# A decoder layer on eight cores: selectors built on the chip, feed-forward weights loaded in nine pieces, and new orders on every engine

## The chip, the cores and the metric

The kernel runs on all 8 cores of one Trainium2 chip; each core works through two of the sixteen sequences and the cores don't talk to each other. The metric is the device time of one launch in microseconds (us), taken from the slowest core. Each core has five engines with queues of their own: PE (TensorE, matmuls), DVE (VectorE), ACT (ScalarE), POOL (GpSimd) and SP (SyncE, which here only issues transfers). They meet through semaphores.

## The reference

One post-norm decoder layer over `x` (16 sequences, 256 tokens, 256 features), with a second input `ctx` of the same shape:

```python
def attention(xq, xkv, causal):                       # 16 heads of 16 features
    s = softmax(mask(q @ k.T * scale, causal))        # scale 1/16 (self), 1/4 (cross)
    return (s @ v) @ w_o
x = layernorm(x + self_attention(x))                  # causal, no biases
x = layernorm(x + cross_attention(x, ctx))            # with biases
x = layernorm(x + (silu(x @ Wg.T) * (x @ Wu.T)) @ Wd.T)   # hidden 768, int weights / 127
```

## The kernel before

**Steps and orders.** The work of one core is cut into named steps, such as `project.sk1.0` (project the keys of sequence 1 for the self stage), `scores.s0.5` (head 5 of the self stage, sequence 0) or `exps.c1.3` (head 3 of the cross stage, sequence 1). The self stages are s0 and s1, the cross stages c0 and c1, one per sequence, and the feed-forward follows. `TABLES` lists by hand, for each engine, the order of its steps; in PE's table a number behind the colon is the PSUM bank that the step writes. Every engine works through its own list in order, and every wait is on a count that follows from these lists. So a step that waits holds up all that stands behind it on that engine.

**One attention stage.** `round` splits a loaded float32 matrix into a high part (ACT) and a low part (DVE or POOL), so that PE can multiply in its fast format in three terms. `project` makes queries and keys with 12 matmuls; ACT drains the high part and DVE the low part. `stack` multiplies them by 0/1 matrices (the tile `select`) so that each head gets a slot of 64 rows, which holds the high parts, the low part and one row for the row maximum. `scores` multiplies queries with keys, and DVE takes the row maxima. `maxima` turns eight heads' maxima on PE, ACT copies them to `max_t`, and SP sends them with a DMA of 8 KB into the free row of `stack_q`: the queries of those heads are then complete and `exps` (the same product, turned, with the maximum subtracted by the product itself) can start. ACT takes the exponentials, POOL clears the upper triangle (self stages), `weigh` multiplies with the values, `normalise`, `turn` and `output` finish the stage, and `stats` and `norm` make the layer norm. There are eight maxima transfers, two to a stage.

**Loads.** SP issues its loads first of all, in the order x0, sq, sk (256 KB each), ident, b_qk, x1, sv, ctx0, ck, ctx1, cv and five more. POOL issues `select` (536 KB) and the causal mask at its start, and the feed-forward weights `gate_up` (1536 KB) and `down_w` (768 KB) in two transfers, ahead of its step `("round", "sv", 0)`. PE first runs 25 matmuls on a zero tile (`WARM_UPS`).

In ACT's list `round.sk.0` stands ahead of `project.sq0.0`; in PE's list `exps.s0.0` stands ahead of the rest of the s0 and s1 scores:

```python
if n % GROUP_HEADS == 0:
    pe.wait_ge(sem["max_sent_%s_%d" % (what, n // GROUP_HEADS)], 16)
```

Of the kernel before, what the change touches and what calls it, by code (L numbers as in the profile page):

```python
# [48 lines left out]
FEED_FORWARD_BEFORE = ("round", "sv", 0)  # L49

WARM_UPS = 25
# [4 lines left out]
        scores.s0.0:1.1:2.2:3.3:4.4:5.5:6.6:7.7:0 stack.sq0.3:1 project.sk1.0:2 project.sq1.0:3
        scores.s0.8:7.9:4.10:5.11:0.12:1 maxima.s0.0:2 stack.sk1.2:6 value.sv.1:7 stack.sq1.2:4.0:3 stack.sk1.1:2
        stack.sq1.1:1 stack.sk1.0:6 scores.s0.13:0 exps.s0.0:7 scores.s0.14:4 exps.s0.1:3.2:2 scores.s0.15:1
        scores.s1.0:5.1:6.2:0 exps.s0.3:7 value.sv.0:3 stack.sk1.3:4 maxima.s0.1:2 stack.sq1.3:5 exps.s0.4:7.5:6.6:1
        scores.s1.3:0.4:3.5:4.6:2 exps.s0.7:5 weigh.s0.0:6 exps.s0.8:7.9:0.10:3 scores.s1.7:5.8:1 exps.s0.11:6  # L60
        weigh.s0.1:2 maxima.s1.0:7 scores.s1.9:4 exps.s0.12:0.13:5.14:3.15:6 scores.s1.10:1.11:2.12:7 weigh.s0.2:0
        scores.s1.13:4.14:3.15:1 exps.s1.0:5.1:6 weigh.s0.3:2 exps.s1.2:7.3:5.4:4.5:0.6:1.7:6 maxima.s1.1:2
        normalise.s0.1:3.0:7 weigh.s1.0:5 turn.s0.1:2.0:1 exps.s1.8:6.9:3.10:0.11:7 weigh.s1.1:4
        exps.s1.12:1.13:6.14:0.15:3 output.s0.0:2.1:1 weigh.s1.2:3.3:7 project.ck0.0:0 normalise.s1.0:2.1:6
        transpose.x1.0:4.1:1 project.ck1.0:3 turn.s1.1:5.0:7 stack.ck0.0:2 project.cq0.0:6 output.s1.1:0 stack.ck0.1:1
        output.s1.0:4 stack.cq0.3:5.0:7.1:3 stack.ck1.0:2 stack.cq0.2:6 scores.c0.0:0.1:5.2:4.3:7 stack.ck1.1:1
        transpose.x1.3:2.2:3 stack.ck0.2:5.3:7 stack.ck1.2:1 scores.c0.4:4.5:3.6:6.7:2 project.cq1.0:0
        scores.c0.8:1.9:4.10:5.11:6.12:7 maxima.c0.0:3 stack.ck1.3:2 value.cv.0:1 stack.cq1.1:0.2:2.0:5
        scores.c0.13:3.14:6.15:4 exps.c0.0:7.1:0.2:2.3:1 value.cv.1:5 maxima.c0.1:3 stack.cq1.3:7 scores.c1.0:4.1:6
        exps.c0.4:2.5:1 scores.c1.2:0.3:3 exps.c0.6:5 weigh.c0.0:7 exps.c0.7:4 scores.c1.4:2 exps.c0.8:3  # L70
        scores.c1.5:5.6:1 exps.c0.9:6.10:7 scores.c1.7:0 exps.c0.11:4 weigh.c0.1:2 exps.c0.12:3.13:6 scores.c1.8:1
        exps.c0.14:7 scores.c1.9:0 maxima.c1.0:4 exps.c0.15:5 scores.c1.10:2.11:3.12:1.13:7 weigh.c0.2:4.3:0
        scores.c1.14:5.15:6 exps.c1.0:2.1:1.2:4.3:7 normalise.c0.0:3.1:0 maxima.c1.1:5 exps.c1.4:6.5:1.6:2.7:4
        turn.c0.0:3.1:5 weigh.c1.0:0 exps.c1.8:7.9:2.10:4.11:3 output.c0.0:1.1:6 weigh.c1.1:5
# [7 lines left out]
        stack.sk0.2 stack.sq0.3 round.sv.0 project.sk1.0 project.sq1.0 maxima.s0.0 round.ctx1.0 round.cv.0 stack.sk1.2
        value.sv.1 stack.sq1.2.0.1 stack.sk1.0 exps.s0.0.1.2.3 round.ck.0 value.sv.0 maxima.s0.1 stack.sq1.3
        exps.s0.5.4.7.6 weigh.s0.0 exps.s0.8.9.10.11 weigh.s0.1 maxima.s1.0 exps.s0.12.14.13.15 round.ctx0.0 exps.s1.0
        weigh.s0.2 exps.s1.1 weigh.s0.3 exps.s1.2.3 maxima.s1.1 exps.s1.6.7.5.4 turn.s0.0 exps.s1.8.10.9 turn.s0.1
        exps.s1.12.15.11.14.13 weigh.s1.1 round.cq.0 weigh.s1.2.0.3 project.ck0.0 transpose.x1.1.0 project.ck1.0
        turn.s1.1.0 stack.ck0.0 project.cq0.0 stack.cq0.3.0 stack.ck0.1 stack.ck1.0 stack.cq0.1 stack.ck1.1
        transpose.x1.2.3 stack.cq0.2 stack.ck1.2 stack.ck0.2.3 project.cq1.0 stack.ck1.3 maxima.c0.0 stack.cq1.1.2.0
        exps.c0.0.2.3.1 maxima.c0.1 stack.cq1.3 exps.c0.4.6.5 weigh.c0.0 exps.c0.7.8.9.10.11 weigh.c0.1 exps.c0.12.14
        maxima.c1.0 exps.c0.15.13 weigh.c0.2.3 exps.c1.1.0.2 maxima.c1.1 exps.c1.3.6.7 turn.c0.0 exps.c1.5.4 turn.c0.1  # L90
        exps.c1.11.9 weigh.c1.0 exps.c1.8.10.12.13.15.14 transpose.x2.1.0 weigh.c1.2.1.3 turn.c1.0 gate.0.1.0
# [4 lines left out]
        round.x0.0 round.sq.0 round.sk.0 project.sq0.0 project.sk0.0 stack.sk0.3.1 scores.s0.0.1.2.6.3.4.7
        project.sk1.0 scores.s0.5.8.9 project.sq1.0 scores.s0.12.11 stack.sk1.1 scores.s0.10.13.14 scores.s1.0.1
        scores.s0.15 scores.s1.2 stack.sk1.3 scores.s1.3.4.6.5.7.8.9.10.11.12.13.15.14 normalise.s0.1.0 output.s0.0.1
        stats.s0.1.0 norm.s0.1.0 normalise.s1.0.1 project.ck0.0 transpose.x1.1.0 project.ck1.0 project.cq0.0
        output.s1.1 stats.s1.1 output.s1.0 stats.s1.0 norm.s1.1.0 scores.c0.1.3.2 transpose.x1.2.3  # L100
        scores.c0.0.4.6.5.7.8 project.cq1.0 scores.c0.10.11.9.12 value.cv.0 scores.c0.13.15.14 value.cv.1
        scores.c1.0.3.1.2.4.6.7.5.8.9.10.12.13.11.14.15 normalise.c0.0.1 output.c0.0 stats.c0.0 output.c0.1 stats.c0.1
        norm.c0.0.1 transpose.x2.1.0 normalise.c1.0.1 gate.0.1.0 output.c1.0 stats.c1.0 output.c1.1 stats.c1.1
        norm.c1.0 up.0.0 norm.c1.1 up.0.1 gate.0.2 transpose.x2.2.3 gate.0.3 up.0.2 split.0.1 gate.0.4 up.0.3.4
        gate.0.5 split.0.3 up.0.5 gate.1.0.1 up.1.0.1 split.0.5 gate.1.2.3 up.1.2.3 split.1.1 gate.1.4.5 up.1.4.5
# [714 lines left out]
```

## Time and profile before

| what | value |
|---|---|
| median of 3 runs | 132.03 us (130.32 to 132.75) |
| the profiled execution | 131.56 us |
| its span on the slowest core (core 1) | 129.7 us |
| spans of the eight cores | 125.6 to 129.7 us |
| PE busy in the span | 115.7 us (89%) |
| DVE, ACT, POOL busy | 88.7, 78.8, 39.9 us |
| moved by DMA | 7.83 MB |

The profile shows the core that took longest. Its span runs from the first to the last instruction; 131.56 - 129.7 = 1.86 us lie outside it. A busy engine is one that has an instruction open; an engine's idle time is put down to whatever released it. The granted clock is given as a share of full speed: 1.00 is 2.4 GHz for PE and 0.50 is 1.2 GHz.

### The profile page before, as it was taken

How to read it: one execution, taken by the hardware profiler on the slowest of the kernel's cores; microseconds unless marked ns; L12 is line 12 of the kernel's file. 1: busy time of each engine (PE TensorE's matmuls, PEld its weight loads, DVE VectorE, ACT ScalarE, POOL GpSimd, SP SyncE). 2: the span in 40 equal slices, each digit the busy share in tenths (PEclk: the TensorE clock that was granted, in tenths of full speed). 3: DMA queues.
4: the chain of work that ended last, by engine and by line, in shares of the span. 5: the costliest groups of instructions: out<-in, count | busy, mean ns of one | idle time of the engine just before them, and what ended most of it. 6: DMA issues, size and time to landing. Idle time of an engine off the chain costs nothing.

```text
span 129.7 us, 2944 instructions; the slowest of 8 cores (125.6 to 129.7 us)
## 1 busy us (share of the span) xinstructions
PE 115.7 (89%) x1065; PEld 95.2 (73%) x1065; DVE 88.7 (68%) x296; ACT 78.8 (61%) x181; POOL 39.9 (31%) x74
## 2 busy tenths in 40 slices
PE   6992999890999899999999999999999899999950
PEld 2462989880898566779998899776765589999840
DVE  0223289971558894069498999799908368999992
ACT  3203655690539896974848749897897830866200
POOL 7000035100084697988117100000003003245331
PEclk9999999998559999999999999999999999999996
DMA  3899993498000000000000000000000000000013
GB/s 111 136 234 263 265 315 123 124 273 334 2 5 3 3 8 3 0 0 8 0 0 3 5 0 3 3 5 3 0 8 0 0 0 5 0 3 0 8 40 121
DMA packets 3839, 7.83 MB, mean 60 GB/s; under 512 B 528, under 2 KB 1744, under 8 KB 3696
## 3 DMA queue, kind: packets, MB, share of 16 engines
q1 hardware_dynamic: 3344, 4.59, 12.8%
q0 software_dynamic: 480, 3.04, 7.6%
q8 instruction: 9, 0.15, 0.5%
q14 instruction: 6, 0.05, 0.1%
HBM read 7.04 MB, written 0.52 MB: 58 GB/s over the span
## 4 chain that ended last, share of the span: by engine, by line
PE 60%; DVE 16%; DMA 13%; ACT 4%; issue 2%; POOL 1%; SPq 1%; POOLq 1%; DVEq 0%
PE psum L364 11%; PE psum L520 9%; DMA probs<-weights_dram 7%; PE psum L484 7%; DMA stack_q<-max_t 6%; PE psum L508 5%; PE psum L422 5%; PE psum L423 4%; PE psum L437 4%; DVE psum L664 4%; PE psum L462 4%; PE psum L493 3%; DVE psum L662 2%; ACT probs L585 2%; PE psum L451 2%
## 5 line engine op out<-in xcount | busy, mean ns | idle before, releaser
L585 ACT ACTIVATE probs<-psum 128x384 f32<-128x384 f32 (+1 forms) x64 | 30.4, 548 | 5.9 <-PE psum L467 4.5
L657 DVE TENSOR_REDUCE neg_max<-psum 128x2 f32<-128x512 f32 x32 | 19.8, 684 | 0.7 <-PE psum L437 0.6
L753 POOL TENSOR_TENSOR rstd_x<-spread_x,half 128x1 f32<-128x1 f32 x8 | 4.7, 587 | 41.8 <-DVE spread_x L709 41.8
L762 POOL TENSOR_SCALAR_AFFINE_SELECT probs<-probs 128x256 f32<-128x256 f32 x32 | 12.3, 407 | 16.9 <-ACT probs L585 16.8
L664 DVE CUSTOM_DVE_ANT_0 psum<-psum,causal 128x256 f32<-128x256 f32 x32 | 14.9, 467 | 0.0
L662 DVE CUSTOM_DVE_ANT_0 psum<-psum,causal 128x128 f32<-128x128 f32 x32 | 10.3, 323 | 5.2 <-PE psum L441 5.0
L571 ACT ACTIVATE stack_q<-psum 128x512 fp32r<-128x512 f32 x16 | 9.0, 602 | 4.7 <-PE psum L423 4.5
L462 PE MATMUL psum<-stack_q,stack_sk 64*128 64x256 f32 x32 | 7.1, 373 | 3.8 <-DMA stack_q<-max_t 3.6
L520 PE MATMUL psum<-turned_x_hi,gate_up 128*128 128x256 f32 x48 | 10.3, 295 | 0.0
L520 PE MATMUL psum<-turned_x_lo,gate_up 128*128 128x256 f32 x48 | 9.6, 282 | 0.0
L364 PE MATMUL psum<-turned_x_hi,w_hi 128*128 128x256 f32 x24 | 7.2, 302 | 2.6 <-DVE w_lo L622 2.6
L422 PE MATMUL psum<-projected_k_hi,select 128*128 128x256 f32 x32 | 9.2, 315 | 0.1
L484 PE MATMUL psum<-probs,values_cv 128*32 128x256 f32 x128 | 8.4, 384 | 0.0
L423 PE MATMUL psum<-projected_k_lo,select 128*128 128x256 f32 x32 | 8.4, 287 | 0.0
L422 PE MATMUL psum<-projected_q_hi,select 128*128 128x256 f32 x32 | 8.3, 292 | 0.0
L369 PE MATMUL psum<-idle 128*128 128x512 bf16 x25 | 7.2, 458 | 1.1 <-DVE idle L612 1.1
L462 PEld LDWEIGHTS psum<-stack_q,stack_sk 64*128 64x128 f32 x32 | 4.4, 199 | 5.0 <-issue 4.4
L508 PE MATMUL psum<-w_whole,o_turned 128*128 128x256 f32 x32 | 8.0, 388 | 0.0
L423 PE MATMUL psum<-projected_q_lo,select 128*128 128x256 f32 x32 | 7.9, 280 | 0.0
L520 PEld LDWEIGHTS psum<-turned_x_hi,gate_up 128*128 128x128 f32 x48 | 7.5, 191 | 0.6 <-issue 0.4
L437 PE MATMUL psum<-stack_ck,stack_q 64*128 64x256 f32 x64 | 7.6, 306 | 0.0
L520 PEld LDWEIGHTS psum<-turned_x_lo,gate_up 128*128 128x128 f32 x48 | 7.5, 191 | 0.0
(126 smaller groups left out, 342.2 us busy)
## 6 DMA issues: line engine op xcount, KB each, us to landing
gate_up<-gate_up_dram POOLq DMA_DIRECT2D x1, 1536.0 KB, 9.1
probs<-weights_dram SPq DMA_DIRECT2D x3, 256.0 KB, 9.1
down_w<-down_dram POOLq DMA_DIRECT2D x1, 768.0 KB, 10.4
select<-selectors_dram POOLq DMA_DIRECT2D x1, 536.0 KB, 9.4
o_un<-x_turned_dram SPq DMA_DIRECT2D x2, 256.0 KB, 6.9
r<-ctx_turned_dram SPq DMA_DIRECT2D x2, 256.0 KB, 8.7
values_cv<-weights_dram SPq DMA_DIRECT2D x2, 256.0 KB, 8.9
w_whole<-weights_dram SPq DMA_DIRECT2D x2, 256.0 KB, 9.9
```

Of the source, the lines that this page charges most:

```text
L364: last = nc.tensor.matmul(dst, l(k), r(k), start=(n == 0), stop=(n == len(terms) - 1))
L422: nc.tensor.matmul(dst, select[:, at_high:at_high + P], high[:, b, t // 4, :], start=True, stop=False)
L423: last = nc.tensor.matmul(dst, select[:, at_low:at_low + P], low[:, b, t // 4, :], start=False, stop=True)
L437: last = nc.tensor.matmul(bank[:, qt * SEQ:(qt + 1) * SEQ], q[rows, t, base + qt * P:base + (qt + 1) * P], k[rows, t, base:base + SEQ], st ...
L462: nc.tensor.matmul(bank[:, 0:SEQ], k[rows, t, base:base + P], q[rows, t, base:base + SEQ], start=True, stop=True)
L484: last = nc.tensor.matmul(bank[c * 32:(c + 1) * 32, first_q:SEQ], v[:, QT * b + kt, 4 * n + c, :], probs[:, probs_slot(("exps", what, 4 * ...
L508: last = nc.tensor.matmul(bank[:, 0:D], o_turned[:, n, k, :], w_whole[:, WHOLE.index(name), k, :], start=(k == 0), stop=(k == DK - 1))
L520: last = nc.tensor.matmul(bank[:, 0:SEQ], gate_up[:, int(kind == "up"), k, n * P:(n + 1) * P], part[:, what, k, :], start=((part, k) == te ...
L585: nc.scalar.activation(probs[:, probs_slot(step), 0:width], bank[:, 0:width], ACT.Exp, scale=CROSS_SCALE if what[0] == "c" else SELF_SCALE ...
L657: nc.vector.tensor_reduce(neg_max[:, par, :, at], bank.rearrange("p (t k) -> p t k", t=QT), AX, ALU.max, negate=True).then_inc(sem["row_ma ...
L662: nc.vector.tensor_tensor_reduce(bank[:, 0:P], bank[:, 0:P], causal[:, P:2 * P], -1.0, -MASKED, ALU.add, ALU.min, accum_out=neg_max[:, par ...
L664: nc.vector.tensor_tensor_reduce(bank[:, P:3 * P], bank[:, P:3 * P], causal[:], -1.0, -MASKED, ALU.add, ALU.min, accum_out=neg_max[:, par, ...
```

## The change

Six things are edited together.

1. **Selectors.** `select` is no longer loaded. POOL clears it with a memset and writes its ones with four `affine_select` instructions. So that this pattern is regular, the columns of the query and key weights are laid out anew on the host (`slots`). PE's stacks wait for a count of five on `selected`.
2. **Feed-forward weights.** `gate_up` comes in six pieces and `down_w` in three, of 256 KB each. They are steps in POOL's list, and six of them wait for a step of the cross stages (`PACE`).
3. **SP's loads** are steps in SP's list. x1 is issued right behind sk; the loads of b_vo, so, x_in, cq and co are issued between the maxima transfers.
4. **Row ranges.** `scores` reads 48 rows of a slot and `exps` 49, where both read 64.
5. **Warm-ups** go from 25 to 19.
6. **All five tables** are new.

The core of the diff, with one line of the tables:

```diff
-FEED_FORWARD_BEFORE = ("round", "sv", 0)
-
-WARM_UPS = 25
+PIECE = 512
+PIECES = {"gate_up": 2 * DK * HIDDEN // PIECE, "down": HK * D // PIECE}
+
+PACE = {("gate_up", 3): ("row_max", ("scores", "c0", 1)), ("gate_up", 4): ("row_max", ("scores", "c0", 6)),
+        ("gate_up", 5): ("row_max", ("scores", "c0", 11)), ("down", 0): ("exps", ("exps", "c0", 3)),
+        ("down", 1): ("exps", ("exps", "c0", 9)), ("down", 2): ("exps", ("exps", "c0", 14))}
+
+WARM_UPS = 19
...
-        project.sq0.0:0 project.sk0.0:1 stack.sq0.1:2.2:3.0:4 stack.sk0.0:5.3:6.1:7.2:0
+        project.sq0.0:0 project.sk0.0:1 project.sk1.0:2 project.sq1.0:3 stack.sq0.0:4 stack.sk0.3:5.0:6.1:7
...
-            for name in ("x0", "sq", "sk"):
-                load(name)
-            sp.dma_start(ident[:], ident_in).then_inc(arrived["ident"], 16)
...
             for step in ORDERS["sp"]:
                 kind, what, n = step
+                if kind == "load":
+                    dst, src = source_of(what)
+                    sp.dma_start(dst, src).then_inc(arrived[what], 16)
...
-                    if what in ("sq0", "sk0"):
-
-                        pe.wait_ge(arrived["select"], 16)
+                    pe.wait_ge(selected, 5)
...
-                    b, rows, t = int(what[1]), slice((n % 2) * SLOT, (n % 2 + 1) * SLOT), n // 2
+                    b, rows, t = int(what[1]), slice((n % 2) * SLOT, (n % 2) * SLOT + MAX_ROW), n // 2
...
+            pool.dma_start(causal[:], mask_in).then_inc(arrived["mask"], 16)
+            nc.gpsimd.memset(select[:].bitcast(f32), 0.0).then_inc(selected, 1)
+            pool.wait_ge(selected, 1)
+            for s in range(2):
+                for copy, first, last in ((0, HD, 3 * HD), (1, 3 * HD, 4 * HD)):
...
+                    nc.gpsimd.affine_select(out=blocks, in_=blocks, compare_op=ALU.not_equal, fill=1.0, base=-s * SLOT,
+                                            pattern=[[-1, FOURTHS], [0, (last - first) // HD], [-FOURTHS, HD]],
+                                            channel_multiplier=1).then_inc(selected, 1)
...
-            pool.dma_start(select[:], selectors).then_inc(arrived["select"], 16)
-            pool.dma_start(causal[:], mask_in).then_inc(arrived["mask"], 16)
...
-                if step == FEED_FORWARD_BEFORE:
-
-                    pool.dma_start(flat(gate_up), w_gate_up).then_inc(arrived["gate_up"], 16)
-                    pool.dma_start(flat(down_w), w_down).then_inc(arrived["down"], 16)
+                if kind == "load":
+
+                    part = slice(n * PIECE, (n + 1) * PIECE)
+                    dst, src = {"gate_up": (flat(gate_up), w_gate_up), "down": (flat(down_w), w_down)}[what]
+                    if (what, n) in PACE:
+                        name, at = PACE[what, n]
+                        pool.wait_ge(sem[name], AFTER[name][at])
+                    pool.dma_start(dst[:, part], src[:, part]).then_inc(arrived[what], 16)
```

**POOL, from its start to the first masks of s0.** `causal` is the mask, `probs` holds the exponentials, and an AFFINE_SELECT on `probs` is the mask of one head. Before:

```order
L727 DMA select<-selectors_dram 128x1072
L728 DMA causal<-mask_dram 128x256
L734 ISA
L734 TENSOR_TENSOR turned_x_lo<-o_un,turned_x_hi 128x512
L734 TENSOR_TENSOR w_lo<-probs,w_hi 128x512
L737 DMA gate_up<-gate_up_dram 128x3072
L738 DMA down_w<-down_dram 128x1536
```

The two large transfers stand ahead of every mask. In the changed kernel the place of the first piece, on the same engine, is this:

```order
L776 AFFINE_SELECT probs<-probs 128x2x128 x12
L757 MEMSET values_cv 128x64x15
L758 MEMSET values_cv 128x64
L776 AFFINE_SELECT probs<-probs 128x2x128 x6
L752 DMA gate_up<-gate_up_dram 128x512
L776 AFFINE_SELECT probs<-probs 128x2x128 x6
L744 TENSOR_TENSOR w_lo<-x,w_hi 128x512
L776 AFFINE_SELECT probs<-probs 128x2x128 x8
L767 TENSOR_TENSOR rstd_x<-spread_x,half 128x1
L752 DMA gate_up<-gate_up_dram 128x512
```

The first piece is issued behind the masks of 18 heads (all of s0 and two of s1), the second when the self stages' layer norms begin; the other seven stand behind that.

**ACT, from its first load to the drains of the first stacks.** `o_un` holds x0 and later x1 as loaded, `probs` holds sq, sk and sv, `turned_x_hi` and `w_hi` are their high parts, and `projected_q_hi` and `projected_k_hi` are the drains of `project`. Before:

```order
L545 CAST turned_x_hi<-o_un 128x512
L545 CAST w_hi<-probs 128x512 x2
L554 ACTIVATE projected_q_hi<-psum 128x512
L554 ACTIVATE projected_k_hi<-psum 128x512
L571 ACTIVATE stack_q<-psum 128x2x256 x3
```

And in the changed kernel:

```order
L547 CAST turned_x_hi<-o_un 128x512
L547 CAST w_hi<-probs 128x512 x2
L547 CAST turned_x_hi<-o_un 128x512
L556 ACTIVATE projected_q_hi<-psum 128x512
L556 ACTIVATE projected_k_hi<-psum 128x512 x2
L547 CAST w_hi<-probs 128x512
L547 CAST turned_ctx_hi<-r 128x512
L556 ACTIVATE projected_q_hi<-psum 128x512
L573 ACTIVATE stack_q<-psum 128x2x256
```

The rounding of x1 now stands ahead of the first drain, and all four projections are drained ahead of the first stack.

## Rows read from the trace of the kernel before

**Rows 1.** The page: the span, PE's busy time, the warm-ups.

```profile
span 129.7 us, 2944 instructions; the slowest of 8 cores (125.6 to 129.7 us)
...
PE 115.7 (89%) x1065; PEld 95.2 (73%) x1065; DVE 88.7 (68%) x296; ACT 78.8 (61%) x181; POOL 39.9 (31%) x74
...
L369 PE MATMUL psum<-idle 128*128 128x512 bf16 x25 | 7.2, 458 | 1.1 <-DVE idle L612 1.1
```

**Rows 2.** Stretches: length, busy PE, PEld, DVE, ACT, POOL; clock, DMA share, GB/s.

```profile
32.59:38.58 5.99, 5.99 (x35) 5.70 (x36) 3.37 (x20) 2.95 (x6) 2.75 (x5) 0.50 0.01 3
7.93:32.59 24.66, 17.91 (x148) 16.44 (x147) 14.24 (x64) 12.02 (x22) 3.61 (x4) 0.98 0.79 241
32.59:124.92 92.33, 90.89 (x894) 75.94 (x894) 70.62 (x222) 64.25 (x156) 32.09 (x58) 0.97 0.01 2
124.92:129.70 4.78, 0.00 (x1) 0.00 (x0) 2.31 (x8) 0.00 (x0) 1.74 (x3) 0.75 0.32 110
```

**Rows 3.** The chain that ended last: start, length, what.

```profile
1.70 9.09 DMA probs<-weights_dram
...
24.72 7.74 DMA stack_q<-max_t
...
60.26 1.43 PE psum L364 x12
```

**Rows 4.** The timeline of PE: start, length, line, in brackets the idle time before.

```profile
12.30 0.35 PE L364 MATMUL psum<-turned_x_hi,w_hi 128*128 128x256 f32 x1 [2.59 <-DVE w_lo L622]
...
32.59 0.59 PE L462 MATMUL psum<-stack_q,stack_sk 64*128 64x256 f32 x2 [3.63 <-DMA stack_q<-max_t]
```

**Rows 5.** DMA issues, core 1: size, and median us from issue to landing.

```profile
gate_up<-gate_up_dram POOLq DMA_DIRECT2D x1, 1536.0 KB, 9.1
...
down_w<-down_dram POOLq DMA_DIRECT2D x1, 768.0 KB, 10.4
select<-selectors_dram POOLq DMA_DIRECT2D x1, 536.0 KB, 9.4
```

**Rows 6.** Stretches of one microsecond around the landing of the maxima.

```profile
31.00:32.00 1.00, 0.00 (x0) 0.00 (x0) 0.00 (x0) 0.00 (x0) 0.00 (x0) 0.87 0.95 368
32.00:33.00 1.00, 0.41 (x4) 0.44 (x5) 0.00 (x0) 0.00 (x0) 0.00 (x0) 0.50 0.14 49
```

**Rows 7.** The timeline of POOL: the issue of gate_up.

```profile
22.11 0.56 POOL L737 DMA_DIRECT2D gate_up<-gate_up_dram  x1
```

**Rows 8.** A later maxima transfer (c0): ACT writes it, PE reads it.

```profile
76.55 0.35 ACT L564 CAST max_t<-psum 8x256 fp32r<-8x256 f32 x1
...
79.05 0.28 PE L462 MATMUL psum<-stack_q,stack_ck 64*128 64x256 f32 x1
```

**Rows 9.** The timeline from 6 to 11 us: ACT and DVE.

```profile
6.15 0.62 ACT L545 CAST w_hi<-probs 128x512 fp32r<-128x512 f32 x1 [1.77 <-DMA probs<-weights_dram]
6.80 0.69 DVE L622 TENSOR_TENSOR w_lo<-probs,w_hi 128x512 fp32r<-128x512 f32 x1 [1.69 <-ACT w_hi L545]
...
10.81 0.62 ACT L545 CAST w_hi<-probs 128x512 fp32r<-128x512 f32 x1 [4.04 <-DMA probs<-weights_dram]
```

**Rows 10.** The loads of x0 and x1: x1's issue on SP, and both landings.

```profile
3.12 1.68 SPq L317 DMA_DIRECT2D o_un<-x_turned_dram  x1
...
DMA to landing us min/median/max: 2.9/6.9/10.8
```

**Rows 11.** The timeline of POOL: a memset, a rounding, three masks.

```profile
0.84 0.90 POOL L724 MEMSET values_sv<- 128x960 f32 x1
...
17.50 1.28 POOL L734 TENSOR_TENSOR turned_x_lo<-o_un,turned_x_hi 128x512 fp32r<-128x512 f32 x1 [14.45 <-ACT turned_x_hi L545]
...
37.34 1.12 POOL L762 TENSOR_SCALAR_AFFINE_SELECT probs<-probs 128x256 f32<-128x256 f32 x3
```

**Rows 12.** Core 4, one stretch near the start; columns as in rows 2.

```profile
12.50:17.50 5.00, 5.00 (x32) 5.00 (x32) 0.89 (x2) 2.29 (x5) 0.00 (x0) 0.66 0.97 286
```

**Rows 13.** Core 1, the stretch in which s0 and s1 overlap.

```profile
40.00:49.00 9.00, 8.18 (x126) 5.78 (x124) 8.42 (x52) 8.42 (x23) 7.00 (x17) 1.00 0.02 5
```

More of the change, by code:

```diff
@@ L54 @@
     "pe": """
-        project.sq0.0:0 project.sk0.0:1 stack.sq0.1:2.2:3.0:4 stack.sk0.0:5.3:6.1:7.2:0
[L56 to L74, printed above, removed]
@@ new lines @@
+        stack.sq0.1:1 stack.sk0.2:0 scores.s0.0:2.1:4.2:3.3:5.4:6.5:7.6:1.7:0 value.sv.0:2 stack.sq1.1:7
+        stack.sq0.3:4.2:0 stack.sq1.2:6.3:1 scores.s0.8:2.9:7.10:3.11:0.12:4.13:5.14:1 maxima.s0.0:6 stack.sk1.0:2
+        stack.sq1.0:5 value.sv.1:6 exps.s0.0:0.1:4.2:2 scores.s0.15:1 scores.s1.0:5 exps.s0.3:7 scores.s1.1:6
+        exps.s0.4:3 stack.sk1.1:2 maxima.s0.1:7 stack.sk1.2:1 scores.s1.2:3.3:5.4:4 exps.s0.5:7.6:2.7:0 weigh.s0.0:6
+        scores.s1.5:1 exps.s0.8:7.9:5 scores.s1.6:2.7:4 exps.s0.10:0.11:6 weigh.s0.1:3 exps.s0.12:1.13:7
@@ new lines @@
+        scores.s1.8:0.9:5 exps.s0.14:2.15:6 maxima.s1.0:4 stack.sk1.3:1 value.cv.0:2 weigh.s0.2:5 scores.s1.10:6.11:4
+        exps.s1.0:0.1:3.2:7.3:1 scores.s1.12:2 weigh.s0.3:5 scores.s1.13:6 exps.s1.4:4.5:3 scores.s1.14:0.15:7
+        exps.s1.6:5.7:2 value.cv.1:1 maxima.s1.1:6 normalise.s0.1:4.0:2 weigh.s1.0:0.1:3 turn.s0.0:5
+        exps.s1.8:7.9:6.10:2.11:4.12:3.13:1.14:0.15:5 output.s0.0:7 turn.s0.1:6 project.ck0.0:1 output.s0.1:0
+        weigh.s1.2:5.3:7 stack.ck0.3:2 normalise.s1.1:6 stack.ck0.1:4 normalise.s1.0:3 transpose.x1.0:1 turn.s1.1:5
@@ L82 @@
[L82 to L91, printed above, removed]
@@ L92 @@
-        turn.c1.1 gate.0.3.2 transpose.x2.2.3 gate.0.4 split.0.0.1 gate.0.5 split.0.2.3 gate.1.0.1 split.0.4.5
-        gate.1.2 split.1.0 gate.1.3 split.1.1 gate.1.4.5 split.1.2.3.4.5
+        round.x0.0 round.sq.0 round.sk.0 round.x1.0 project.sq0.0 project.sk0.0 project.sk1.0 round.sv.0 round.ctx0.0
+        project.sq1.0 stack.sq0.0 round.ctx1.0 stack.sk0.0 stack.sq0.1 stack.sk0.2 round.cv.0 value.sv.0 stack.sq1.1
+        stack.sq0.2.3 stack.sq1.3.2 maxima.s0.0 round.ck.0 stack.sk1.0 stack.sq1.0 value.sv.1 exps.s0.2.3.4.1
@@ L94 @@
 """,
     "dve": """
[L96 to L105, printed above, removed]
@@ L106 @@
-        split.1.3 down.0.1 split.1.5 stats.y0.1 down.0.0 stats.y0.0 down.1.1 norm.y0.1 stats.y1.1 down.1.0 stats.y1.0
-        norm.y0.0 norm.y1.1.0
+        round.x0.0 round.sq.0 round.sk.0 project.sk0.0 project.sq0.0 project.sk1.0 project.sq1.0 stack.sk0.3.1
+        scores.s0.0.5.1.7.4.6.2.3.8.13.11.12.14.9.10.15 scores.s1.0 stack.sk1.1 scores.s1.1.3.4.2.5.6.7.9.8
+        stack.sk1.3 value.cv.0 scores.s1.10.11.12.13.14.15 normalise.s0.0.1 value.cv.1 output.s0.0 stats.s0.0
+        project.ck0.0 output.s0.1 stats.s0.1 norm.s0.0 normalise.s1.1 norm.s0.1 normalise.s1.0 transpose.x1.1.0
@@ L659, in _ @@
                     else:
-                        if (what, n) == ("s0", 0):
+                        if leads("dve", step, [s for s in ORDERS["dve"] if s[0] == "scores"]):
                             dve.wait_ge(arrived["mask"], 16)
```

126 lines of the change are left out of this document (75 added, 51 removed).

## The prediction

> **What bounds the kernel now.** I read the page first: PE is busy for 115.7 of 129.7 us, more than any other engine [rows 1]. So I read PE's idle time next, by stretches [rows 2]. The reader is to see three parts there. From PE's first real matmul at 7.93 us to 32.59 us it is busy for 17.91 of 24.66 us, so 6.75 us are idle. From 32.59 to its last matmul at 124.92 us it is busy for 90.89 of 92.33 us: 1.44 us idle in 92. Then come 4.78 us in which PE has nothing left (layer norm and stores). So the front is where PE loses time, and behind it PE is the bound.
>
> The chain of waits names what it loses it to, and both items are transfers: 9.09 us for a weight (sk) and 7.74 us for the maxima of s0 [rows 3]. PE's own timeline gives the idle time before the two matmuls that followed: 2.59 us and 3.63 us, together 6.22 of the 6.75 us [rows 4].
>
> The second wait costs more than its length. For 5.99 us behind it the granted clock is 0.50, that is 1.2 instead of 2.4 GHz, with PE busy throughout [rows 2]. At the full clock that work would have taken about half, so about 3.0 us more are lost. PE had been idle before the fall; the first wait, of 2.59 us, had no such fall on this core.
>
> Why does a transfer of 8 KB take 7.74 us? It was sent at 24.72 us. `gate_up` had been issued at 22.11 us [rows 7], and landed 9.1 us later, `down_w` right behind it; together 2304 KB [rows 5]. In the microsecond before the maxima landed (32.46 us) the DMA engines were 95% busy, in that microsecond 14% [rows 6]. So the maxima landed as the stream of weights ran out. A later maxima transfer with no such stream is far shorter: ACT starts the copy at 76.55 us and PE reads the result at 79.05 us, so copy, issue, transfer and wait together took 2.50 us [rows 8].
>
> **The change part by part.** *Feed-forward weights.* POOL's order puts the first 256 KB piece behind 18 masks of `exps`, so no byte of these weights can be in flight when the maxima of s0 are sent. That transfer should take 2.1 us (2.50 less most of ACT's 0.35), not 7.74: 5.6 us less, more than PE's whole wait of 3.63 us. What is late next is PE itself: its order has two more stacks and a `value` ahead of `exps.s0.0`, about 2.4 us of work (the 12 matmuls of a `project` or `value` take 1.43 us [rows 3], the four of a stack a third of that). So I take the wait at 0 to 0.5 us, and the 3.0 us of half clock as gone with it.
>
> Here a rule speaks against the reading. The Trainium skill, "DMA: Bandwidth & Descriptors", Queues, rings and completion order, says that each DMA engine takes turns between the queue rows it has work for, packet by packet. By that rule a transfer of 8 KB on SP's queue would not stand behind the whole of POOL's, and cutting POOL's into pieces would change nothing; the 7.74 us above speak against it. Were the maxima slow for a reason of their own, the 3.63 and 3.0 us would stay (a rival below).
>
> *Selectors.* 536 KB less compete with the first loads. Ahead of the landing of x1 (itself counted) stood 1090 KB on SP's queue and 664 KB on POOL's; now it is 1024 and 128 KB, 66%. x1 was issued at 3.12 and landed after 10.8 us, at 13.9 us [rows 10]; from the first issue at 0.81 us that is 13.1 us, and 66% of it puts the landing at 9.4 us. Bounds: 8 us if the engines stay as even as with x0, 11.5 us if they lag as before. POOL pays for the selectors: a memset of 1088 elements against 0.90 us for 960, and four selects. Their pattern is not in the trace; a contiguous one of 256 elements takes 0.37 us [rows 11], so for 64 or 128 elements I bound each by 0.1 and 1.3 us (a rounding of 512) and take 0.4: 1.0 + 1.6 us, from about 1.5 us on. The selectors are ready at 4 to 8 us. The first stack can't come before four projections (below, some 13 us), so this costs nothing; the cover is 5 us or more.
>
> *Start.* PE's first real matmul waits for sq: landed at 6.15 us, then ACT 0.62 and DVE 0.69 us, 7.46 us [rows 9], but the warm-ups ran until 7.93 us. Six fewer at 0.29 us [rows 1] end them 1.7 us sooner, so sq sets the start. With less traffic I put it at 7.3 us (bounds 6.6 and 9). ACT's order made the first wait worse: it stood at sk until 10.81 us, with the drain of a finished projection behind it [rows 9]. Now it stands at x1 as well, before the first drain. But PE has no need of that drain until four projections are made: sk at 9.7 us at the latest, then x1 plus 0.62 us on ACT plus 1.28 us on POOL [rows 11], at 11.3 us. PE makes sq0 until 8.8, sk0 until 11.1, then sk1 and sq1 until 14.2 us. Idle: 1.5 us (bounds 0.5 and 4), where 2.59 us and 0.5 us of small gaps were. Such a gap can cost the clock, too: core 4 shows 0.66 over the 5 us after its first wait [rows 12], which is 1.7 us of work lost; this belongs to the upper end.
>
> *Waits on POOL.* The paced pieces make POOL wait for DVE and ACT in c0. Queued behind them are the four residuals and the layer norm of c0. Both are wanted by `output.c0` and later only, which needs all exponentials of c0, and the last pace is the fourteenth of them: nothing. The first `gate` needs all six pieces, but stands behind most of c1: nothing.
>
> *Later loads.* The loads of cq and b_vo, 512 KB, go out between the two maxima transfers of s0, and x_in and so behind the second; at the 241 GB/s of the front [rows 2] 512 KB take 2.1 us, and the second maxima are due eight heads after the first. I take 0. Seven pieces of the weights come around c0, where three maxima transfers are sent. By 7.74 us for some 2304 KB a piece costs a transfer behind it 0.6 to 0.9 us; two can meet. PE has stacks to do meanwhile. I take 0.5 us in all (bounds 0 and 3).
>
> *Row ranges, table order.* 48 rows in place of 64 leave the matmul count and the columns the same: nothing, and no reason for a gain or a loss. PE's work is the same set of steps, so behind the front PE stays the bound. New orders can open gaps or close the 1.44 us: I take 0.5 us more (bounds -1.4 and 3). The end keeps its 4.78 us: the same steps.
>
> *The sum.* PE's real work: 17.91 + 90.89 = 108.8 us, less 3.0 us of half clock, 105.8 us. New span: 7.3 (start) + 105.8 + 1.5 (front idle) + 0.3 (maxima) + 1.44 + 0.5 (orders) + 0.5 (pieces) + 4.78 = 122.1 us. Outside the span lay 131.56 - 129.7 = 1.86 us: 124.0 us, 7.6 us under the profiled execution (131.56) and 8.1 under the median of the runs (132.03). A measurement of this kernel tells about 2% from no change, here 2.6 us.
>
> **The rivals.** *More is gained.* The sum treats PE's busy time as incompressible. In the stretch from 40 to 49 us PE, DVE and ACT are all above 90% [rows 13], so a matmul there may be open while it waits for a bank, and the overlap of s0 and s1 now comes 6 to 8 us sooner, with two value projections moved forward. The weight loads have 75.94 us where PE has 90.89 us [rows 2]; if a fifth of these 15 us is hidden waiting that better orders remove, 3 us go: 121 us. For it: the new tables move work forward. Against it: 92 us with so little idle time. The Trainium skill, "Trainium Kernel Development and Optimization", Best Practices, holds that weight-load busy time and not matmul busy time tells the distance from the roof; by that rule this rival is likelier than I make it.
>
> *The front gives half back.* x1 late, a fallen clock on the slowest core, or DVE as the bound while it reads 32 heads' scores: DVE is 94% busy in rows 13. With the upper ends of the start (9 us, 4 us idle) less what overlaps, 3 us: 127 us.
>
> *The change doesn't do what it says.* The maxima keep their 7.74 us. Then only the start is better (7.93 + 2.59 against 7.3 + 1.5, about 1.7 us): 130 us.
>
> *Slower.* POOL's pieces meet the maxima of the cross stages. Place: c0.0, c0.1 and c1.0. Price: at most 7.74 - 2.1 = 5.6 us each with a stall of PE, and up to 3.0 us of half clock behind each, 26 us at the extreme; less the 7.6 us won, up to 150 us. It turns the sign once each of the three costs over 2.5 us. For that two or more pieces (512 KB) would have to hold a transfer as long as a third of the stream did; by bytes they cost 1.7 us. I price it at 137 us.
>
> **How the numbers follow.** Forecast 124.0 us (122.3 to 126): 0.58. More gained (119.5 to 122.3): 0.16. Half given back (126 to 129.3): 0.14. Not done, about 130 us: 0.07. Slower: 0.05. The likeliest is the forecast. The range 120.6 to 128 leaves out the two last cases and the ends of the second and third, some 0.2. Under 129.4 us (2% faster) lie 0.88; within 2% 0.07; slower 0.05.
>
> **What would show it.** In the trace of the changed kernel: PE's first real matmul near 7.3 us; four projections in a row with 1 to 2 us idle; the selects over by 8 us; the transfer of s0's first maxima near 2 us and `exps.s0.0` at about 27.8 us instead of 32.59 us (7.3 + 1.5 + the 17.91 us that PE had done by then, and 1.1 us more, as one `value` more and one stack less stand ahead of it); granted clock 1.00 right behind it; PE idle under 6 us between its first real matmul and its last; no wait over 1 us on the maxima of c0 and c1. It is wrong if PE waits for x1 beyond 12 us on most cores, if a maxima transfer of the cross stage takes over 4 us, or if PE's busy time itself changes by more than 2 us from 105.8 us.

## The result, and the profile of the changed kernel

The changed kernel takes **125.24 us** (median of 4 runs, 125.12 to 126.96), the kernel before 131.78 us beside it: ratio **0.9569 [0.944, 0.9699]**. The forecast was 124.0 us, with a range of 120.6 to 128.0. Runs in which one die was disturbed are left out of every ratio and of the table of core figures, while a median with its range is that of all runs of its kernel.

The profiled run took 126.96 us, so it is the longest of the four; 2.56 us of it lie outside the span, 1.86 us in the forecast. Its spans by core show one core apart from the others, with the lowest clock:

```profile
core 4: 120.0 us, clock 0.999
core 5: 124.4 us, clock 0.969
core 6: 119.8 us, clock 0.997
```

The page of core 5: the span, PE's busy time, the granted clock and the DMA share in 40 slices (3.1 us each). They answer to [rows 1].

```profile
span 124.4 us, 2947 instructions; the slowest of 8 cores (119.8 to 124.4 us)
PE 115.0 (92%) x1059; PEld 95.0 (76%) x1059; DVE 88.7 (71%) x296; ACT 79.1 (64%) x181; POOL 45.6 (37%) x85
...
PEclk9997699999999999999999996799999999999998
DMA  1999000005160031030120522332100000000013
```

The half clock at slices 10 to 12 of before is gone. Two falls stand elsewhere, at slices 4 and 5 and at 25 and 26. Stretches of that core: PE's first real matmul to the first exponent matmul of s0, on to PE's end, and the rest; they answer to [rows 2]. Below them stand the two falls (the second also by its three us at half clock alone), and the stretch in which c0 and c1 overlap.

```profile
7.05:28.72 21.67, 19.66 (x157) 18.66 (x157) 13.30 (x62) 12.82 (x24) 7.68 (x6) 0.92 0.25 73
28.72:119.58 90.86, 89.58 (x885) 74.23 (x884) 71.64 (x226) 63.72 (x154) 32.59 (x64) 0.98 0.17 45
119.58:124.40 4.82, 0.00 (x0) 0.00 (x0) 2.28 (x8) 0.00 (x0) 1.20 (x2) 0.91 0.32 109
...
9.20:14.20 5.00, 3.53 (x17) 3.56 (x18) 0.86 (x2) 2.31 (x4) 1.27 (x1) 0.67 0.61 177
...
74.00:79.50 5.50, 5.37 (x46) 3.60 (x50) 5.24 (x9) 3.64 (x9) 1.94 (x3) 0.69 0.40 97
76.00:79.00 3.00, 3.00 (x31) 1.86 (x33) 3.00 (x6) 1.38 (x3) 1.94 (x3) 0.50 0.36 87
...
64.00:79.00 15.00, 14.75 (x132) 12.14 (x132) 15.00 (x26) 11.25 (x23) 4.30 (x7) 0.89 0.29 72
```

Front idle is 2.01 us where it was 6.75. Behind it 1.28 us are idle in 91. Each fall costs some 1.7 us: 5.00 us at 0.67 and 5.50 us at 0.69 lose 1.65 and 1.70. No other core of this run falls behind its first real matmul.

PE's timeline at three places (start, length, line, and in brackets the idle time before) answers to [rows 4]: the first real matmul, `project.sk0`, and the first exponent matmul of s0, which waits for nothing.

```profile
7.05 0.36 PE L369 MATMUL psum<-turned_x_hi,w_hi 128*128 128x256 f32 x1 [0.24 <-DVE w_lo L624]
...
10.67 0.36 PE L369 MATMUL psum<-turned_x_hi,w_hi 128*128 128x256 f32 x1 [2.01 <-DVE w_lo L624]
...
28.72 0.39 PE L464 MATMUL psum<-stack_q,stack_sk 49*128 49x256 f32 x2
```

ACT's timeline: sk and x1 rounded the moment that they land, and the copy of s0's first maxima (answers to [rows 9] and [rows 8]).

```profile
9.18 0.62 ACT L547 CAST w_hi<-probs 128x512 fp32r<-128x512 f32 x1 [3.00 <-DMA probs<-weights_dram]
9.86 0.62 ACT L547 CAST turned_x_hi<-o_un 128x512 fp32r<-128x512 f32 x1
...
26.42 0.36 ACT L566 CAST max_t<-psum 8x256 fp32r<-8x256 f32 x1 [0.47 <-PE psum L453]
```

The copy starts at 26.42 us, and PE reads the result at 28.72 us: 2.3 us at most, where [rows 3] had 7.74 us for the transfer alone. The chain that ended last still holds the load of sk, and no maxima transfer among its longest pieces:

```profile
1.70 7.46 DMA probs<-weights_dram
```

POOL's timeline shows the selectors done by 4.5 us, and the page's DMA issues how soon each piece lands (answers to [rows 11] and [rows 5]).

```profile
2.04 1.02 POOL L726 MEMSET select<- 128x1088 f32 x1
3.29 1.19 POOL L732 TENSOR_SCALAR_AFFINE_SELECT select<-select 128x128 fp32r<-128x128 f32 x4 [0.24 <-POOL select L726]
```
```profile
gate_up<-gate_up_dram POOLq DMA_DIRECT2D x6, 256.0 KB, 3.1
...
down_w<-down_dram POOLq DMA_DIRECT2D x3, 256.0 KB, 2.9
```

### The profile page after: what moved, and what is told of

The parts are those of the page before. It is cut to its first block, busy times and chain, and to the rows that moved or that the text cites. A ratio compares the mean times of both kernels' runs of the same rounds, so it can differ in the third digit from the quotient of the medians.

```text
span 124.4 us, 2947 instructions; the slowest of 8 cores (119.8 to 124.4 us)
## 1 busy us (share of the span) xinstructions
PE 115.0 (92%) x1059; PEld 95.0 (76%) x1059; DVE 88.7 (71%) x296; ACT 79.1 (64%) x181; POOL 45.6 (37%) x85
## 4 chain that ended last, share of the span: by engine, by line
PE 56%; DVE 26%; DMA 6%; ACT 4%; issue 4%; POOL 1%; SPq 1%; POOLq 1%; DVEq 0%
PE psum L369 12%; PE psum L486 10%; DMA probs<-weights_dram 6%; PE psum L424 5%; PE psum L425 5%; PE psum L510 4%; PE psum L464 4%; DVE psum L666 4%; DVE neg_max L659 4%; PE psum L439 4%; ACT probs L587 3%; DVE hidden L695 3%; DVE psum L664 3%; DVE gated L686 2%; PE psum L495 2%
## 5 line engine op out<-in xcount | busy, mean ns | idle before, releaser
L595 ACT COPY o_un<-psum 128x256 f32<-128x256 f32 x16 | 5.9, 374 | 8.0 <-PE psum L486 7.9
L369 PE MATMUL psum<-turned_x_hi,w_hi 128*128 128x256 f32 x24 | 7.7, 322 | 2.3 <-DVE w_lo L624 2.3
L486 PE MATMUL psum<-probs,values_cv 128*32 128x256 f32 x128 | 9.3, 419 | 0.1
L439 PE MATMUL psum<-stack_ck,stack_q 48*128 48x256 f32 x64 | 8.4, 319 | 0.0
L369 PEld LDWEIGHTS psum<-turned_x_hi,w_hi 128*128 128x128 f32 x24 | 5.3, 220 | 2.9 <-DVE w_lo L624 2.9
L369 PE MATMUL psum<-turned_x_hi,w_lo 128*128 128x256 f32 x24 | 7.5, 311 | 0.0
L439 PEld LDWEIGHTS psum<-stack_ck,stack_q 48*128 48x128 f32 x64 | 6.5, 202 | 1.2 <-DVE neg_max L659 0.4
```

What stands on the lines that cost most here:

```text
L369: last = nc.tensor.matmul(dst, l(k), r(k), start=(n == 0), stop=(n == len(terms) - 1))
L439: last = nc.tensor.matmul(bank[:, qt * SEQ:(qt + 1) * SEQ], q[rows, t, base + qt * P:base + (qt + 1) * P], k[rows, t, base:base + SEQ], st ...
L486: last = nc.tensor.matmul(bank[c * 32:(c + 1) * 32, first_q:SEQ], v[:, QT * b + kt, 4 * n + c, :], probs[:, probs_slot(("exps", what, 4 * ...
```

## The experiments

The time is that of the slowest of eight cores, so two figures are worked out from the spans listed with each run: the median of all its cores, and the mean over the runs of the slowest core. Lowest clock is the lowest mean clock of any core in any run.

| kernel | ratio to before | median core, us | slowest core, us | lowest clock |
|---|---|---|---|---|
| before (11 runs beside e8) | 1 | 126.8 | 128.8 | |
| selectors alone (e12) | 0.9951 [0.9903, 0.9998] | 126.2 | 127.9 | 0.955 |
| weights late alone (e1) | 0.9841 [0.9782, 0.9899] | 123.2 | 126.7 | 0.976 |
| both (e8) | 0.9564 [0.9497, 0.9632] | 122.6 | 123.2 | 0.988 |
| the whole change | 0.9569 [0.944, 0.9699] | 120.9 | 123.6 | 0.963 |
| the same again (e11) | 0.9608 [0.9525, 0.969] | 121.4 | 123.7 | 0.970 |
| change, 64 rows (e5) | 0.9492 [0.9386, 0.9598] | 120.6 | 122.0 | 0.975 |
| 64 rows, mask late (e9) | 0.9498 [0.9431, 0.9565] | 120.7 | 122.2 | 0.986 |

The theory after the first result: the weights in front of the maxima and the traffic at the start explain the gain. The rivals: the DMA queues share by turns, so that the weights were not the cause; and the new orders brought it. The chips differ between runs, so each ratio is taken against runs of the kernel before on the same chip.

**Weights late, alone (e1).** The kernel before, with the two transfers issued behind another rounding:

```diff
-FEED_FORWARD_BEFORE = ("round", "sv", 0)
+FEED_FORWARD_BEFORE = ("round", "cq", 0)
```


> The kernel before with one number changed: the two feed-forward transfers are issued ahead of the rounding of cq (at 56 us in the trace of before) and not at 22 us. Theory (the weights in front of s0's maxima cost 3.6 us of wait and 3.0 us of half clock): the first maxima land within 2.5 us, PE's wait on them and the fall of the clock behind it are gone, the time falls by 5 to 6.5 us, to 125.2 to 126.8. Rival (the new orders or the selectors bring the gain): less than 2 us, above 129.5. Rival (the maxima are slow for a reason of their own): the transfer stays near 7.7 us and the time at 131.5.

Measured: 128.87 us (128.25 to 130.71), so the expectation was missed. No core waits for maxima, and the median core gains 3.6 us; the slowest gains 2.1. In the profiled run that is core 2, which waits for sk (first fence: PE's timeline) and then works at the lower clock (second: 13 to 18 us, clock 0.66).

```profile
13.53 0.36 PE L364 MATMUL psum<-turned_x_hi,w_hi 128*128 128x256 f32 x1 [3.98 <-DVE w_lo L622]
```
```profile
13.00:18.00 5.00, 4.47 (x25) 4.50 (x26) 1.68 (x3) 1.84 (x4) 0.00 (x0) 0.66 0.97 248
```

**Weights in front again (e2).** The changed kernel, its nine pieces replaced by two whole transfers behind `round.ctx1`:

```diff
-exps.s1.1.3 load.gate_up.0 exps.s1.7 ... load.down.2
+exps.s1.1.3 exps.s1.7 ...
+                if step == ("round", "ctx1", 0):
+                    pool.dma_start(flat(gate_up), w_gate_up).then_inc(arrived["gate_up"], 16)
+                    pool.dma_start(flat(down_w), w_down).then_inc(arrived["down"], 16)
```


> The changed kernel with the feed-forward weights again in two transfers, issued behind the rounding of ctx1, some 3 to 5 us ahead of s0's first maxima. Theory: the maxima land only as the 2304 KB run out, 6 to 8 us after they are sent; PE waits 2 to 4 us and then runs some 5 us at half clock; the time rises by 3.5 to 6.5 us, to 129 to 131.5. Rival (new orders and selectors bring the gain): 125 to 126.5. By the rule that the queues take turns packet by packet the maxima would land in 2 to 3 us and the time stay below 126.

Measured: 135.28 us (134.99 to 136.34), ratio 1.0368 [1.0292, 1.0443]: the wait comes back, and costs more than in the kernel before. On core 0, the slowest of the profiled run (PE's timeline, then a stretch), PE waits 5.40 us, and then the clock stays at 0.50 for 13.48 us, not 5.99 as in [rows 2].

```profile
33.67 0.59 PE L464 MATMUL psum<-stack_q,stack_sk 49*128 49x256 f32 x2 [5.40 <-DMA stack_q<-max_t]
```
```profile
33.67:47.15 13.48, 13.48 (x103) 10.76 (x104) 8.13 (x45) 8.34 (x20) 6.22 (x16) 0.50 0.30 87
```

Not every core fares so. Core 6 waits 5.6 us and falls no longer than a core of the kernel before (its wait, and its clock in 40 slices of 3.2 us):

```profile
PE psum L464 <- DMA stack_q<-max_t: 5.6, 1, 5.6
PEclk9999999998559999999999999999999999999996
```

On five of the eight cores the half clock ends 12 to 15 us behind the first exponent matmul, on the other three 4 to 6 us behind it. That the weights delay the maxima is settled by this run. What kept the clock down is tried with e7.

**More traffic at the start (e3).** The changed kernel, two pieces of `gate_up` issued first of all:

```diff
+            for n in range(2):
+                pool.dma_start(flat(gate_up)[:, n * PIECE:(n + 1) * PIECE], ...).then_inc(arrived["gate_up"], 16)
```


> The changed kernel with two of the six gate_up pieces (512 KB, about what the selectors were) issued by POOL at its very start, ahead of the mask. If the traffic of the selectors cost the start: sk and x1 land 1 to 3 us later, PE is idle 1 to 2.5 us longer before its stacks, the clock falls on more cores, and the time rises by 1 to 3 us, to 126.2 to 128.2. If the start is set by something else (the order of ACT, the landing order on SP's queue): 124.5 to 126.

Measured: 128.49 us (126.94 to 129.22), ratio 0.9785 [0.9701, 0.9868]: a little over the range; against the change it is 2.8 us by the ratios, for 512 KB. The median core goes from 120.9 to 123.9 us. So the start does depend on what else is being loaded.

**Filling the gap (e4).** The changed kernel with six idle matmuls ahead of `project.sk0`:

```diff
+                    if step == ("project", "sq0", 0):
+                        for _ in range(FILLERS):
+                            nc.tensor.matmul(psum[:, BANKS - 1, :], idle[:], ...)
```


> The changed kernel with six more matmuls on the zero tile (about 1.3 us) between project.sq0 and project.sk0, where PE waits for sk on the slower cores. Theory (the slowest core is slow because its clock falls in this gap and PE then works for some 3.5 us at half clock): no core falls below 0.985 in mean clock at the start, the slowest span falls from 123 to 124.4 us to 121.5 to 122.5, the time falls by 1 to 2 us, to 123.2 to 124.2; the two cores without a gap get up to 1.3 us longer. Rival (the slowest core is slow because its loads land late): 125 to 126.5.

Measured: 126.87 us (125.56 to 127.13), ratio 0.9683 [0.9615, 0.9752]: a miss. No core shows a fall at the start in the profiled run, but four cores show one near 77 us. Core 1, stretches from 76 us:

```profile
76.00:77.00 1.00, 0.93 (x8) 0.71 (x9) 1.00 (x2) 1.00 (x4) 0.00 (x0) 0.91 0.25 76
77.00:80.00 3.00, 3.00 (x30) 1.86 (x33) 3.00 (x6) 1.34 (x3) 1.94 (x3) 0.50 0.36 81
```

PE shows busy before and during this fall, but for 0.07 us; the engine that never rests there is DVE. This is the place and the kind of the second fall in the changed kernel. In the kernel before, no core fell in the cross stages. One thing of these matmuls had changed that the prediction set at nothing: the row ranges.

**64 rows again (e5).**

```diff
-                    b, rows, t = int(what[1]), slice((n % 2) * SLOT, (n % 2) * SLOT + MAX_ROW), n // 2
+                    b, rows, t = int(what[1]), slice((n % 2) * SLOT, (n % 2 + 1) * SLOT), n // 2
...
-                    b, rows, t = int(what[1]), slice((n % 2) * SLOT, (n % 2) * SLOT + MAX_ROW + 1), n // 2
+                    b, rows, t = int(what[1]), slice((n % 2) * SLOT, (n % 2 + 1) * SLOT), n // 2
```


> The changed kernel with the score and exponent matmuls on all 64 rows of a slot again, as before, instead of 48 and 49; nothing else differs. Prediction's theory (the row ranges cost nothing and save nothing, since the bits of the result and the columns streamed are the same): 125.2 us, the same as the changed kernel, and the granted clock still falls in the cross stage, at 75 to 80 us, on the slowest core of the profiled run. Rival (fewer rows are what lets the clock fall there with TensorE busy, and what keeps it at the lower level longer after a wait): no core shows a fall in the cross stage, and 1 to 2 us less on the slowest core, 123.2 to 124.5 us. Second rival (more rows draw more, so that the clock falls more): 126 us or more.

Measured: 125.7 us (123.42 to 126.17), ratio 0.9492 [0.9386, 0.9598]. No fall in the cross stage; core 1 over the same work:

```profile
73.00:80.00 7.00, 6.92 (x80) 4.97 (x81) 6.88 (x12) 6.01 (x15) 2.99 (x5) 1.00 0.31 78
```

The slowest core is 122.0 us, a mean of two runs only, against 123.6, but the intervals of the ratios overlap, so by itself the time does not settle what the rows cost.

**64 rows with the filling (e6)**, both edits above:


> The run above together with the six idle matmuls between project.sq0 and project.sk0 that were tried alone before (126.87 us, where the falls at the start were gone and falls in the cross stage came on four cores). If the row ranges cause the falls in the cross stage, both falls are gone here: 122.5 to 123.8 us, and cores closer together. If they do not, it repeats the earlier run: 126 to 127 us with falls at 75 to 80 us.

Measured: 125.35 us (124.24 to 126.5), ratio 0.9601 [0.9537, 0.9665]. Both falls are gone, lowest clock 0.988, as the rows theory has it; the time is not, at 125.35 instead of 122.5 to 123.8. The median core is at 121.3 us, where e5 has 120.6, and a load later than the filling still makes a core wait (core 0: 2.0 us for sk).

**Weights in front, 64 rows (e7)**, the edits of e2 and e5:


> The changed kernel with the weights in two whole transfers in front of the first maxima (135.28 us, a wait of 5.4 us, then 10 to 13 us at the lower clock), with 64 rows for scores and exponents. Theory that few rows hold the clock down: the wait stays near 5 us, the lower clock lasts some 6 us as in the kernel before, and the time is 131 to 132.5 us. If rows play no part and the order of the work behind the wait (score and exponent matmuls alone, with no value or stack matmuls among them) sets how long: 135 us again.

Measured: 132.06 us (130.72 to 133.09), ratio 1.0072 [1.0023, 1.012], against 1.0368 [1.0292, 1.0443] with 49 rows. The same steps in the same order, core 1, which has the longest wait and is the slowest of its run:

```profile
33.12 0.59 PE L464 MATMUL psum<-stack_q,stack_sk 64*128 64x256 f32 x2 [6.23 <-DMA stack_q<-max_t]
```
```profile
33.12:38.52 5.40, 5.40 (x35) 4.80 (x36) 2.86 (x14) 3.26 (x7) 1.89 (x5) 0.50 0.10 37
```

The wait is longer, 6.23 us, yet the lower clock ends after 5.40 us instead of 13.48. The same holds over all cores: they wait 3.2 to 6.2 us here and 3.2 to 5.6 us in e2, and the half clock ends within 5.5 us of the first exponent matmul on all eight, where e2 has five cores at 12 to 15 us. So the row count acts on the clock, though not on every core alike, and behind such a wait it is worth 3.9 us by the ratios.

**Both edits in the kernel before (e8).** e1 with the selectors made on GpSimd (the memset and the four selects of the change, its `slots` and its indexing), orders and rows as before:

```diff
-            pool.dma_start(select[:], selectors).then_inc(arrived["select"], 16)
+            nc.gpsimd.memset(select[:].bitcast(f32), 0.0).then_inc(selected, 1)
...
+                    nc.gpsimd.affine_select(out=blocks, in_=blocks, compare_op=ALU.not_equal, fill=1.0, ...)
```


> The kernel before with both whole transfers of the weights behind the rounding of cq (which alone gave 128.87 us) and the selectors made on GpSimd, their 536 KB not loaded; orders, warm-ups and 64 rows as before. The prediction gave the selectors 1.5 to 2 us through an earlier x1 and sk: 126.5 to 127.5 us, with the wait for sk near 2 us or gone on most cores. Rival (the orders laid anew brought that gain, not the selectors): 128.5 to 129 us, wait for sk unchanged.

Measured: 125.37 us (124.5 to 126.79), ratio 0.9564 [0.9497, 0.9632]: more than expected, and all of the gain of the whole change. The cores lie close together, 121.3 to 122.7 us in the fastest run. In the profiled run PE's first real matmul comes at 8.83 us on core 2, after 25 warm-ups, and sk no longer keeps it waiting there; four other cores wait for sk, 0.5 to 1.6 us, and no core's clock falls.

**The selectors alone (e12)**, e8 with the weights where they were:

```diff
-FEED_FORWARD_BEFORE = ("round", "cq", 0)
+FEED_FORWARD_BEFORE = ("round", "sv", 0)
```


> The kernel before with the selectors made on GpSimd and nothing else: both whole transfers of the weights behind round.sv, as before. The weights alone gave -2 us (128.87), weights and selectors together some -6 (125.37). If the two gains add up, this is 3.5 us under before: 127.5 to 128.5 us. If the wait for the first maxima swallows what the start gains, as it would have swallowed the differences between the cores in the kernel before (the 8 KB stand behind 2304 KB whenever they are issued, and the lower clock follows the wait), TensorE reaches the wait earlier and waits longer, and this is 130 to 131.5 us.

Measured: 130.11 us (129.08 to 130.91) against 130.91, ratio 0.9951 [0.9903, 0.9998]. The gains do not add: by the ratios 0.6 and 2.1 us apart, 5.7 together. By the table they do add on the median core (0.6 and 3.6 us, together 4.2); it is the slowest core on which they do not (0.9 and 2.1, together 5.6). The chain of core 0 names why the weights still decide:

```profile
23.10 7.74 DMA stack_q<-max_t
```

The maxima are sent 1.6 us sooner than in [rows 3], and take the same 7.74 us; the weights are issued sooner by as much, so that the 8 KB follow `gate_up` by 2.61 us in both. Six of the other seven cores fall behind their wait, too. That a core waits *longer* there, as expected, is not shown: 3.7 us on core 0, where [rows 4] had 3.63.

**The change again (e11)**, unaltered, on the chip of the next two:


> The changed kernel itself, unaltered, on the same chip as the next two, as their yardstick, since its first figure comes from four runs on another chip: 125.0 to 126.5 us. With 64 rows the same kernel gave 125.7 us (ratio 0.9492 [0.9386, 0.9598]); if 48 and 49 rows cost time of their own through falls of the clock in the cross stage, they should show on single cores here and in none of the 64-row runs.

Measured: 127.36 us (125.3 to 128.86), ratio 0.9608 [0.9525, 0.969]; the three that enter the ratio took 125.30 to 126.75. Over all runs that enter the ratios, 9 of 88 cores have a mean clock under 0.98 with 48 and 49 rows and the paced weights (the change, e4, e11), and one of 96 with 64 rows and the same weights (e5, e6, e9). In the profiled runs of the change and e4, 5 of 16 cores fall in the cross stages; in those of e5, e6 and e9 none of 24.

**The mask late, 64 rows (e9).**

```diff
-            pool.dma_start(causal[:], mask_in).then_inc(arrived["mask"], 16)
-load.ident.0 load.b_qk.0 load.sv.0
+load.ident.0 load.b_qk.0 load.mask.0 load.sv.0
```


> The changed kernel with 64 rows and the 128 KB causal mask taken from the head of GpSimd's queue to SP's, behind the query and key biases, so that nothing but x0, sq, sk and x1 is under way at the start. If traffic at the start sets the slowest core (512 KB more cost 3.2 us, so 0.8 us for 128 KB by the same rate), sk lands some 0.5 to 1 us earlier, fewer cores wait for it, and the time is 123.8 to 125 us. Rival (the differences between cores come from eight cores reading the same loads, and the mask on its own queue is no part of it): 125.2 to 126 us, waits for sk of up to 2.7 us as with 64 rows alone.

Measured: 124.76 us (123.46 to 125.81), ratio 0.9498 [0.9431, 0.9565]. In time it is as the traffic theory had it, but sk still makes cores wait (core 7: 1.8 us), and against 64 rows alone (0.9492) there is no difference; what the mask does stays open. The runs that enter its ratio lie at 123.46 to 125.25 us, those of the unaltered change on the same chip at 125.30 to 126.75: the two edits together bring some 1.3 us, though the intervals of the two ratios still overlap.

**All pieces at once, ahead of c0's maxima (e10).**

```diff
-PACE = {("gate_up", 3): ("row_max", ("scores", "c0", 1)), ...
+PACE = {("gate_up", 0): ("row_max", ("scores", "c0", 7))}
+        load.gate_up.0.1.2.3.4.5 load.down.0.1.2 residual.x1.2.0.1.3
```


> The changed kernel with all nine pieces issued one after another on GpSimd from the moment the reductions of c0's first eight heads are done, just ahead of c0's first maxima; nothing is paced apart. This puts the transfers where the prediction's slower rival put them. That rival: c0.0, c0.1 and c1.0 maxima wait behind the pieces, TensorE waits 4 to 6 us in all and the clock falls behind it: 130 to 137 us. Against it: the pieces are 256 KB each and the issue takes about a microsecond apiece, so that 8 KB slip in between them and the exponents of c0 start at most 2 us late: 125 to 127.5 us.

Measured: 130.94 us (128.87 to 133.54), ratio 0.9896 [0.9824, 0.9968]. Every core waits for maxima; core 0's wait and the stretch soon behind it:

```profile
75.66 0.35 PE L462 MATMUL psum<-stack_q,stack_ck 49*128 49x256 f32 x1 [2.48 <-DMA stack_q<-max_t]
```
```profile
78.00:86.00 8.00, 8.00 (x66) 4.63 (x65) 4.99 (x9) 4.33 (x11) 0.00 (x0) 0.59 0.32 100
```

On this core, the slowest of its run, 2.48 us of wait and 3.3 us lost in 8.00 us at 0.59 are more than the 3.8 us by which the kernel lies over the change on the same chip (ratios 0.9896 and 0.9608). The issues took 4.9 us for nine, 0.5 us apiece and not one. The slower rival's mechanism exists; the paced pieces keep clear of it.

## Why the prediction was right, and where it was wrong

- **What bounds it: right.** PE's first real matmul came at 7.05 us (forecast 7.3; on the other seven cores 7.45 to 9.63), its end leaves 4.82 us (4.78), and its busy time, 19.66 + 89.58 = 109.24 us less 3.35 us lost at the lower clock, is 105.9 us (105.8).
- **Maxima: right, shown by e1, e2 and e12.** No wait in front of s0's exponents, clock 1.00 behind them; 28.72 us instead of the forecast 27.8. As the prediction reads it, the rule on queues that take turns packet by packet (the Trainium skill, "DMA: Bandwidth & Descriptors", Queues, rings and completion order) would have left e2 as fast as the change; e2 lost 10 us, so the measurement decides against that reading of it here. The size was too high: on the median core the weights are worth 3.6 us (e1), not 6.6. The prediction took the core with the longest wait, 3.63 us, for all; the others waited 1.8 to 3.1 us, and on three of the eight the clock behind it cost 1.7 us and not 3 or more. That makes some 5.3 us in the mean; what took the rest of the gain was not traced.
- **Selectors: the cost right, the worth missed.** They are done at 4.5 us, and x1 landed at 9.86 us (9.4). The prediction gave the start 1.7 us and added it to the rest. e1, e8 and e12 show that it is not a term to add: by the ratios 0.6 us while the weights are early, 3.6 us once they are late. In the profiled run of e1 the slowest core is the one that waits for sk with a fallen clock, and in e8 no core falls.
- **Front idle: mis-sized on the slowest core.** 1.5 us forecast, 2.01 us measured, and the 1.65 us of fallen clock behind it, which the text kept for the upper end, belonged into the sum: the slowest core counts, and in each of the four runs some core's mean clock is 0.983 or less. Cores 4 and 6, which do not wait for sk, are the fastest, at 120.0 and 119.8 us. With six warm-ups less, the change starts PE sooner than e8 on the median core (7.8 against 8.7 us), and six of its cores wait for sk where e8 has four; whether fewer warm-ups only bring this wait to light was not run.
- **Row ranges: wrong.** "Nothing, and no reason for a gain or a loss" is the step that failed. Matmul count and columns are the same, but the clock is not: up to 15 us at half clock behind a wait (e2), where 64 rows in the same order have 5.5 at most (e7), and falls with PE busy in the cross stage, 1.70 us in the profiled run. (e2 and e7 ran on two chips; e11 and e9, on one, point the same way, with a lowest clock of 0.970 against 0.986.) How much of the time of the change they cost is not settled: the slowest core differs by 1.6 us from e5, with overlapping intervals.
- **Orders and pieces.** The orders with all else bring the median core 1.7 us below e8, and the slowest core nothing (123.6 against 123.2). Orders, warm-ups and SP's loads were not run apart, so which of them does it is not shown. Pieces cost 0 (0.5 forecast), and no core of the profiled run waits for maxima; unpaced they cost 3.8 us (e10). The rival put one meeting at up to 5.6 us; it took 2.5 us and the clock.
- **The rivals.** "More is gained" expected hidden waits in PE's busy time. In c0 and c1 they are there: DVE is busy for 15.00 of 15 us, PE shows 14.75 us, its weight loads 12.14. In that stretch the rule that weight loads tell more than matmul busy time (the Trainium skill, "Trainium Kernel Development and Optimization", Best Practices) agrees with the trace: in 76 to 79 us PE is busy for 3.00 us, weight loads for 1.86. But no gain came of it: PE's busy time less the lost clock is still 105.9 us, and DVE has no idle time there.

Sum: against 122.1 us the span of 124.4 has 3.4 us of lower clock and 0.5 us of front idle more, and 1.6 us less for start, maxima, orders and pieces together. With the 0.7 us more outside the span that is 3.0 us over the forecast for this run, and 1.2 us for the median. So the time came near partly by luck: the weights alone were worth a third of what the prediction gave them and the selectors behind them twice as much, and what the rows and the start cost was in part made up elsewhere.

## What to carry to other kernels

Where the time is that of the slowest of eight cores, work out each saving for the median core and for the slowest one: the second stall only shows its price when the first is gone, and two edits that bring 0.6 and 2.1 us alone can bring 5.7 together. Keep bulk transfers clear of a small one that TensorE waits for, and put a stall's price at its length plus what is lost at half clock behind it, which is half of that stretch. An edit that leaves the count and the columns of matmuls as they are may still move the granted clock, so compare the clock by core and stretch, not only the busy time.
